# All four attention projections moved into the opening of a fused attention and expert kernel, and more of its transposes given to the DMA

### What does this kernel compute?

```python
query = einsum('bnc,dc->bnd', ctx, Wq) + bq          # 512 x 128, contraction 256
key   = einsum('bnc,dc->bnd', ctx, Wk) + bk
attention = softmax(einsum('bnd,bmd->bnm', query, key))
x = x + einsum('bln,bmn->blm', layernorm(x), attention)
y = layernorm(x)
top2 = top_k(einsum('bsd,ed->bse', y, W_gate), 2)     # 8 experts
shared = relu(y @ W_up.T) @ W_down.T
x = x + shared + softmax(top2).sum() * (y @ W_expert)
```

### Which lines change?

The context of batches 2 and 3 is loaded early. Their projections (`project_ahead`) run in batch 0, one before the first mix's second half and one behind it; their results lie in two new pairs of tiles until they are used, and the mixes of batches 1 and 2 are no longer interrupted. Attention tiles 2 and 3 of batch 0 and its y tiles 0 and 1 take the same way as all other tiles: ScalarE and VectorE write high and low parts in rows, and a DMA transpose turns them. Three matmuls of the second projection move into the first energies. The second half of the first xT goes from ScalarE to GpSimd, and half of the scaling of `wexp` from GpSimd to ScalarE.

```diff
@@ sync
             load_x(0)
             sp.dma_start(wexpg[:], Wexpg).then_inc(wexp_in, 16)
+            load_ctx(2)
             sp.dma_start(wup[:], WupT).then_inc(wup_in, 16)
+            for m in (2, 3):
+                sp.wait_ge(attn0_split, m - 1)
+                sp.dma_start_transpose(attnT[:, :, m * P:(m + 1) * P], attn[:, m, :]).then_inc(attnT0_in[m - 2], 16)
+            load_ctx(3)
             load_xT(1)
             sp.dma_start(wdown[:], WdownT).then_inc(wdown_in, 16)
...
@@ tensor
+            def project_ahead(b):
+                hi, lo = ctx_hi[b % 2], ctx_lo[b % 2]
+                pe.wait_ge(ctx_hi_ready, b - 1)
+                for i in range(2):
+                    if b == 3:
+
+                        pe.wait_ge(x2_ready, i + 1)
+                    for c in range(CT):
+                        pe.matmul(proj_bank(b, i)[:], wqk_hi[:, c, i, :], hi[:, c, :], start=(c == 0), stop=False)
+                        pe.matmul(proj_bank(b, i)[:], wqk_lo[:, c, i, :], hi[:, c, :], start=False, stop=False)
+                pe.wait_ge(ctx_split, b * CT)
...
                 high_part(0)
+
+                pe.wait_ge(ctx1a_hi_ready, 1)
+                second_high(wqk_hi, 0, 0, first=True)
+                second_high(wqk_lo, 0, 0)
+                second_high(wqk_hi, 0, 1, first=True)
                 pe.wait_ge(qk0_split, 2)
                 low_parts(0)
...
+            def mix_first():
+
+                pe.wait_ge(attnT0_in[0], 16)
+                for t in (0, 1):
+                    mix_product(t, slice(2 * P, 3 * P))
+                pe.wait_ge(attnT0_in[1], 16)
+                for t in (0, 1):
+                    mix_product(t, slice(3 * P, D)).then_inc(mix_ready, 1)
+                for t in (2, 3):
                     mix_product(t, slice(2 * P, D)).then_inc(mix_ready, 1)
...
             mix_product(1, slice(P, 2 * P))
-            turn_first(2)
-            turn_first(3)
             mix_product(2, slice(P, 2 * P))
             pe.wait_ge(exp_ready, 4)
             mix_product(3, slice(0, 2 * P))
-            mix_first((0, 1, 2, 3))
-            turn_y_first(0)
-            energies(1, (0, 1, 2))
-            turn_y_first(1)
-            energies(1, (3,))
+            project_ahead(2)
+            mix_first()
+            project_ahead(3)
+            energies(1, range(KT))
             expert(0, (0, 1))
...
             for b in (1, 2):
-                mix(b, (0, 1))
-                project(b + 1)
-                mix(b, (2, 3))
+                mix(b, range(LT))
@@ vector
+            scale_first(2)
             turned_low(1)
-            inverse_first(3)
-            statistics1(0, (1, 2, 3))
+            attn_low_first(2)
+            scale_first(3)
+            statistics1(0, (1,))
+            attn_low_first(3)
+            statistics1(0, (2, 3))
             variance1(0)
-            turned_low(2)
-            turned_low(3)
             qk_low(1)
+            qk_low(2)
             residual(0, 0)
             residual(0, 1)
+            y_low(0, 0)
             residual(0, 2)
-            y_turned_low(0)
+            y_low(0, 1)
+            qk_low(3)
+            y_low(0, 2)
             residual(0, 3)
-            y_turned_low(1)
```

More of the change, by code:

```diff
@@ L50, in build @@
         qk_lo = sb("qk_lo", [P, 2, L], PART)
+        qk2_hi = sb("qk2_hi", [P, 2, L], PART)
+        qk2_lo = sb("qk2_lo", [P, 2, L], PART)
+        qk3_hi = sb("qk3_hi", [P, 2, L], PART)
+        qk3_lo = sb("qk3_lo", [P, 2, L], PART)
         ex = sb("ex", [P, KT, D])
@@ L56, in build @@
         x2 = sb("x2", [P, LT, D])
-        y = sb("y", [P, 2, D])
         y_hl = sb("y_hl", [P, LT, 2 * D], PART)
@@ L125, in build @@
         wgate_scaled, wgate_hi_ready, wgate_split = sem("wgate_scaled"), sem("wgate_hi_ready"), sem("wgate_split")
+        wexp_b_scaled = sem("wexp_b_scaled")
         wexp_scaled, wexp_hi_ready, wexp_split = sem("wexp_scaled"), sem("wexp_hi_ready"), sem("wexp_split")
@@ L131, in build @@
         ctx_hi_ready, ctx0_split, ctx_split = sem("ctx_hi_ready"), sem("ctx0_split"), sem("ctx_split")
+        xT0b_hi_ready = sem("xT0b_hi_ready")
         xT_hi_ready, xT_split = sem("xT_hi_ready"), sem("xT_split")
@@ L142, in build @@
         attn_hi_ready, attn_split = sem("attn_hi_ready"), sem("attn_split")
+        row_scale0_ready = sem("row_scale0_ready")
+        attn0_hi_ready, attn0_split = sem("attn0_hi_ready"), sem("attn0_split")
+        attnT0_in = [sem(f"attnT0_in{m}") for m in (2, 3)]
         attnT_in = sem("attnT_in")
@@ L149, in build @@
         var2_ready, rstd2_ready, shift2_ready = sem("var2_ready"), sem("rstd2_ready"), sem("shift2_ready")
-        x2_centred, y_ready, y_hi_ready, y_split = (
-            sem("x2_centred"), sem("y_ready"), sem("y_hi_ready"), sem("y_split"))
-        y_turned, y_turned_hi, y_turned_split = sem("y_turned"), sem("y_turned_hi"), sem("y_turned_split")
+        x2_centred, y_hi_ready, y_split = sem("x2_centred"), sem("y_hi_ready"), sem("y_split")
         yT_in = [sem(f"yT_in{t}") for t in range(LT)]
@@ L168, in proj_bank @@
         def proj_bank(b, i):
-            return big[i] if b == 0 else big[6 + i] if b == 1 else big[4 + i]
+            return big[i] if b in (0, 3) else big[6 + i] if b == 1 else big[4 + i]
         def energy_bank(b, m):
@@ L185, in build, with qk_of @@
         first_parts = ((1, slice(0, L), proj_bank(0, 1)), (0, slice(0, P), big[3]), (0, slice(P, L), proj_bank(0, 0)))
[L187 to L193, removed]
+        def qk_of(b):
+            return ((qk_hi, qk_lo), (qk_hi, qk_lo), (qk2_hi, qk2_lo), (qk3_hi, qk3_lo))[b]
         halves = (slice(0, KT // 2), slice(KT // 2, KT))
@@ L232, in turn_y @@
                     sp.wait_ge(expert_ready, b * LT)
-                for t in range(LT) if b >= 1 else range(TURNED_Y, LT):
-                    sp.wait_ge(y_split, nth_sent(b, t))
+                for t in range(LT):
+                    sp.wait_ge(y_split, b * LT + t + 1)
                     sp.dma_start_transpose(yT[:, :, t * P:(t + 1) * P], y_hl[:, t, :]).then_inc(yT_in[t], 16)
@@ L256, in _ @@
                 load_x(b + 1)
-                if b + 2 < B:
-                    load_ctx(b + 2)
                 turn_attn(b + 1)
@@ L277, in product, with second_high, project_second_high @@
                 return mm
-            def project(b):
-                pe.wait_ge(ctx_split, b * CT)
-                hi, lo = ctx_hi[b % 2], ctx_lo[b % 2]
-                for i in range(2):
[L283 to L292, removed]
+            def second_high(w, c, i, first=False):
+                pe.matmul(proj_bank(1, i)[:], w[:, c, i, :], ctx_hi[1][:, c, :], start=first, stop=False)
+            def project_second_high():
+                second_high(wqk_lo, 0, 1)
+                pe.wait_ge(ctx1b_hi_ready, 1)
+                for i in range(2):
+                    second_high(wqk_hi, 1, i)
+                    second_high(wqk_lo, 1, i)
             def project_second_low():
@@ L300, in project_second_low @@
                     mm.then_inc(proj_ready, 1)
+            def project_ahead(b):
[8 more added lines that the diff above has]
+                pe.wait_ge(ctx_split, b * CT)
+                for i in range(2):
+                    for c in range(CT):
+                        mm = pe.matmul(proj_bank(b, i)[:], wqk_hi[:, c, i, :], lo[:, c, :],
+                                       start=False, stop=(c == CT - 1))
+                    mm.then_inc(proj_ready, 1)
             def energies(b, tiles):
-                pe.wait_ge(qk_split, b * 2)
+                pe.wait_ge(qk_split, 4 if b <= 2 else 6)
+                hi, lo = qk_of(b)
                 for m in tiles:
-                    if b == 1:
-                        pe.wait_ge(turned_split, KT)
-                    else:
+                    if b >= 2:
                         pe.wait_ge(out_ready, (b - 2) * LT + m + 1)
                     rows = slice(m * P, m * P + P)
-                    product(energy_bank(b, m)[:], lambda k: qk_hi[:, 0, rows], lambda k: qk_lo[:, 0, rows],
-                            lambda k: qk_hi[:, 1, :], lambda k: qk_lo[:, 1, :], 1).then_inc(energy_ready, 1)
+                    product(energy_bank(b, m)[:], lambda k: hi[:, 0, rows], lambda k: lo[:, 0, rows],
+                            lambda k: hi[:, 1, :], lambda k: lo[:, 1, :], 1).then_inc(energy_ready, 1)
             def project_first():
@@ L367, in turn_first @@
                 pe.wait_ge(attn_ready, m + 1)
-                if m >= 2:
-                    pe.wait_ge(turned_split, m - 1)
                 for k in range(KT):
@@ L372, in turn_first @@
                 mm.then_inc(turned_ready, 1)
[L374 to L379, removed]
             def mix_product(t, cols):
@@ L384, in mix_product @@
                                lambda k: attnT[:, k, cols], lambda k: attnT[:, KT + k, cols], KT)
-            def mix_first(tiles):
-                pe.wait_ge(turned_split, KT)
-                for t in tiles:
```

(135 more changed lines are left out.)

### What did one profiled run look like?

One profiled execution on the slowest core, in us unless ns is written; L12 is line 12 of the kernel. 1 busy time (PEld: TensorE's weight loads), 2 busy tenths in 40 slices (PEclk: granted clock), 3 DMA queues, 4 the chain that ended last, 5 costly groups with the idle time before them and its releaser, 6 DMA issues.

```text
span 202.3 us, 3071 instructions
## 1 busy us (share of the span) xinstructions
PE 197.8 (98%) x1140; PEld 98.5 (49%) x1140; DVE 129.3 (64%) x302; ACT 91.3 (45%) x153; POOL 64.1 (32%) x67
## 2 busy tenths in 40 slices
PE   7899999999999999999999999999999999999995
PEld 2359864444444444454444444454444444544444
DVE  2678899899722878678822588686854693136323
ACT  4688797699100445846400254757600541044000
POOL 1498898639920212000950123000640330000000
PEclk9999999999999999999999999999999999999999
DMA  6999203974252052892072122795002047100023
GB/s 223 335 428 407 118 5 60 303 178 86 81 230 104 0 103 56 256 264 54 2 259 104 52 52 57 151 257 113 3 24 80 17 88 178 33 0 0 3 104 104
DMA packets 32511, 25.12 MB, mean 124 GB/s; under 512 B 28016, under 2 KB 28400, under 8 KB 31216
## 3 DMA queue, kind: packets, MB, share of 16 engines
q1 hardware_dynamic: 32496, 24.93, 42.0%
HBM read 13.91 MB, written 4.19 MB: 89 GB/s over the span
## 4 chain that ended last, share of the span: by engine, by line
PE 87%; DVE 8%; DMA 2%; ACT 1%; issue 0%; SPq 0%; DVEq 0%; ACTq 0%
PE big L274 27%; PE big L276 27%; PE big L275 27%; DMA ctx_sb<-in_ctxT 2%; DVE wup_lo L812 1%; DVE row_max L735 1%; DVE stats L789 1%; DVE x L786 1%; PE big L371 1%; PE big L319 1%; DVE y_hl L800 1%; PE big L431 1%; DVE yT L806 1%; PE big L433 1%; PE big L349 1%; DVE qk_lo L722 1%
## 5 line engine op out<-in xcount | busy, mean ns | idle before, releaser
L598 ACT ACTIVATE x<-x,neg_mean 128x512 f32<-128x512 f32 x16 | 11.5, 720 | 56.7 <-DVE neg_mean L795 56.7
L974 POOL TENSOR_TENSOR rstd<-var,minus_half 128x1 f32<-128x1 f32 x16 | 11.7, 733 | 53.5 <-DVE neg_mean L795 53.4
L962 POOL TENSOR_TENSOR xT_lo<-xT_sb,xT_hi 128x1024 f16<-128x1024 f32 x8 | 16.9, 2133 | 35.2 <-ACT xT_hi L551 35.2
L856 DVE SCALAR_TENSOR_TENSOR base<-big,base 128x512 f32<-128x512 f32 (+2 forms) x18 | 11.4, 631 | 23.8 <-PE big L276 23.8
L275 PE MATMUL big<-attnT,xT_hi 128*128 128x512 f16 (+2 forms) x84 | 26.5, 323 | 0.0
L276 PE MATMUL big<-attnT,xT_lo 128*128 128x512 f16 (+2 forms) x84 | 26.5, 323 | 0.0
L274 PE MATMUL big<-attnT,xT_hi 128*128 128x512 f16 (+2 forms) x84 | 26.4, 323 | 0.0
L274 PE MATMUL big<-wdown_hi,hT_hi 128*128 128x512 f16 (+2 forms) x72 | 25.2, 355 | 0.0
L275 PE MATMUL big<-wdown_lo,hT_hi 128*128 128x512 f16 (+2 forms) x72 | 25.2, 355 | 0.0
L276 PE MATMUL big<-wdown_hi,hT_lo 128*128 128x512 f16 (+2 forms) x72 | 25.2, 355 | 0.0
L274 PE MATMUL big<-yT,wup_hi 128*128 128x512 f16 x64 | 24.3, 379 | 0.2 <-DVE wup_lo L812 0.2
(11 more groups left out here) (136 smaller groups left out, 345.2 us busy)
## 6 DMA issues: line engine op xcount, KB each, us to landing
x_sb<-in_x SPq DMA_DIRECT2D x4, 1024.0 KB, 5.5
out<-base SPq DMA_DIRECT2D x15, 256.0 KB, 2.4
xT_sb<-in_xT SPq DMA_DIRECT2D x3, 1024.0 KB, 4.7
ctx_sb<-in_ctxT SPq DMA_DIRECT2D x4, 512.0 KB, 5.6
wexpg<-in_Wexpg SPq DMA_DIRECT2D x1, 1040.0 KB, 11.9
xT_sb<-in_xT SPq DMA_DIRECT2D x2, 512.0 KB, 7.5
wup<-in_WupT SPq DMA_DIRECT2D x1, 1024.0 KB, 13.9
wdown<-in_WdownT SPq DMA_DIRECT2D x1, 1024.0 KB, 9.1
```

What stands on the lines that cost most here:

```text
L598: nc.scalar.activation(x2[:, t, :], x2[:, t, :], ACT.Identity, bias=neg_mean2[:, b, t:t + 1]).then_inc(x2_centred, 1)
L856: nc.vector.scalar_tensor_tensor(out=base[:, t, cols], in0=to[:, cols], scalar=1 / W_SCALE**2, in1=base[:, t, cols], op0=ALU.mult, op1=ALU ...
L962: nc.gpsimd.tensor_tensor(xT_lo[:, half, :], xT_sb[:, half, :], xT_hi[:, half, :], ALU.subtract).then_inc(xT_split, 1)
L974: nc.gpsimd.tensor_tensor(rstd2[:, b, t:t + 1], var2[:, b, t:t + 1], minus_half[:, 0:1], ALU.pow).then_inc(rstd2_ready, 1)
```

### How long did it take before?

| what | value |
|---|---|
| profiled execution, its own time | 204.49 us |
| its span | 202.3 us |
| TensorE busy | 197.8 us (98%) |
| VectorE / ScalarE / GpSimd busy | 129.3 / 91.3 / 64.1 us |
| TensorE's share of the chain that ended last | 87% |
| TensorE's waits, all that the trace lists | 1.2 us (start), 0.5 us (qk_lo), 0.2 us (wup_lo) |

### What was predicted before the run?

TensorE, busy 98% of the span, was taken to bound the kernel. Turns of 1.76 us plus a filled wait of 0.49 us gave 2.25 us; less about 0.85 us of waits, 1.4 us: 203.2 us, range 202.3 to 204.7.

### What happened to the run time?

New time over old: 0.9935, so faster.

The kernel after took 203.36 us, the median of six runs (203.16 to 203.64), against 204.66 us before: a ratio of 0.9935 with a 95% interval of 0.9918 to 0.9952, or 1.30 us less. The profiled execution took 203.16 us, its span is 201.4 us, 0.9 us shorter than before.

What follows compares the result with a forecast made beforehand.

Steps and rivals of the forecast that it cites:

- What is taken away: On TensorE: sixteen fp32 transposes of attention and y tiles, 1.76 us, and the filled qk_lo wait, 0.49 us; together 2.25 us.
- Only matmul time taken away, or a wait added or filled, moves the end.: Whole kernel: TensorE is busy 98% of the span and waits 0.7 us in all once started, so it sets the time.
- About 0.85 us given back as waits: In the opening: VectorE, GpSimd and ScalarE are nearly full, so about 0.85 us of the 2.25 us returns as TensorE waits.
- about 1 us: Before the up product: TensorE waits about 1 us for wup_lo, overlapping the possible wait for attention tile 3.
- Up to 0.8 us of waiting for attention tile 3: First mix of batch 0: turned tiles land 3.3 us after issue, about when needed; tile 3 may cost up to 0.8 us.
- should just arrive: Batch 0's y tiles, 3.1 us from issue to landing, just arrive behind the projection and the energies.
- VectorE has two more pairs of qk_lo: VectorE in the opening: two more pairs, 1.40 us each, before the maxima of batch 1, with wup_lo behind those.
- After batch 0 everything has slack: Behind batch 0: everything has slack; the projections of batches 2 and 3 cost the same where they now stand.

### Why was the prediction right?

The forecast was 203.2 us, the measured time 203.36 us. The main cause: TensorE got through the first mix of batch 0 sooner, because eight fp32 transposes of attention tiles and a wait of 0.49 us for qk_lo are gone from in front of it. VectorE's work from the first residual to wup_lo hangs on that mix and sets when the up product begins. With only the TensorE time of the attention turns put back the kernel took 204.25 us, 0.89 us more; with only the three filling matmuls moved back, 204.05 us; with the TensorE time of all the turns and the wait put back, 204.59 us against 204.53 us before.

One part of the forecast's closeness is luck. Of the 1.30 us that the time fell, only 0.95 us lie between the first and the last instruction (median spans of 202.5 and 201.55 us); the other 0.35 us lie outside, where no row shows what takes them, and the prediction had no term for them. Inside the span the two causes are worth somewhat more than 0.95 us, and the rest of the change takes some of it back: with all the TensorE time put back the median span was 202.8 us, against 202.4 us before in the same series.

- **What is taken away: 1.76 us of turns and 0.49 us of waiting, together 2.25 us.** Near as an account of TensorE. With half of wup_lo (the low part of W_up, which VectorE makes) left out of both kernels, so that VectorE no longer holds the up product, they lie 2.23 us apart by their medians (204.14 and 201.91 us) and 2.05 us by their median spans. The wait was read too small: from start to start it took 0.66 us.
- **"Only matmul time taken away, or a wait added or filled, moves the end."** Too simple: of the time taken away only the part ahead of the first residual counted. With the TensorE time of the two y turns (0.88 us) put in again behind the mix the kernel took 203.35 us, no more than without, since a wait absorbs it.
- **About 0.85 us given back as waits.** Right in place, and in size for the most part: TensorE waits 0.84 us for wup_lo where "about 1 us" was forecast, and without half of wup_lo the up product starts 0.97 us sooner and the kernel takes 201.91 us. That the size came out is in part luck, for it does not follow from the terms that were named. Two more pairs of qk_lo on VectorE, 2.80 us, would end wup_lo at 39.12 + 2.80 = 41.92 us; TensorE, later by two projections and earlier by the savings, would come at 39.17 + 5.18 - 2.25 = 42.10 us and wait for nothing; a wait for attention tile 3 would move both. In the run wup_lo ended at 43.40 us.
- **Up to 0.8 us of waiting for attention tile 3.** Wrong: there is none. The projection put ahead of the second half of the mix runs to the mix's start at 22.82 us without a gap. Tile 3 lands at about 22.9 us, and the mix, which takes tile 2 first, needs it from 24.16 us on. The prediction had no term for this order, which sets the first residual 0.70 us later.
- **The y tiles "should just arrive".** Not quite: TensorE waits 0.27 us for the last one before the gates. That costs nothing while wup_lo ends later; with half of wup_lo left out it is what remains.
- **VectorE has two more pairs of qk_lo, 1.40 us each, before wup_lo.** Right, but only one of them lengthens its stretch from the first residual to wup_lo, which grew from 16.27 to 18.37 us by that pair and an idle 0.76 us. The other is done before the first residual, for which VectorE waits 0.31 us even so.
- **"After batch 0 everything has slack."** The runs agree: from the up product to the last matmul the kernel takes 5.19 us less, and the two projections moved out of there are 5.18 us of matmuls. Moving them gained nothing by itself (204.59 us with all the TensorE time put back).

The Trainium skill, page "Perfetto Trace Analysis", section "Optimization Strategy", says that a kernel can have several regimes with different most-contended engines, and that one should look for the gaps on the engine in question and for what ends them. This case agrees: TensorE is 98% busy over the span, but its longest gap once it has started, 0.84 us and ended by VectorE, decides what work taken from it is worth.

### What carries over to other kernels?

Time taken from the busiest engine is gained only up to the next place where it meets an engine that is nearly as full. Before adding up savings, find the chain on that other engine, see where it starts and where it is waited for: savings ahead of its start count in full (0.89 us here for eight transposes), savings between its start and the wait count for nothing, as far as the wait outlasts them (203.36 us without the same eight, 203.35 us with them). Putting dummy work of the same size at either place tells the two apart in one run each.

### What did the runs show of the hardware?

- Eight fp32 transposes of 128x128 hold TensorE for 0.88 us, 0.11 us each, back to back. The Trainium skill, page "TensorE: Matmul & The Clock Gate", section "Part 4: PE-mode transpose", gives about 390 ns for one 128x128 bf16 transpose in isolation and about 275 ns in a kernel. This trace has 0.27 us as the duration of a single row, near the second figure though in fp32; what turns in a row take is the distance of their starts, well under half of that.
- The first matmuls vary from one execution to the next, as the timelines below show, first of the kernel before, then of the one after. Before, the first two matmuls of the first projection start 0.22 us apart, after, 0.42 us, although the granted clock reads 1.00 (the 2.4 GHz level) in both; the first energies start at 8.17 us and at 8.45 us, and at 8.56 us with everything put back. That is 0.3 to 0.4 us, as much as a third of the gain. It goes with the execution and not with the kernel: in the profiles of the kernel after with half of wup_lo left out, and of the one with the three matmuls moved back, the first energies start at 8.20 us.

```profile
5.36 0.39 PE L319 MATMUL big<-ctx_hi,wqk_hi 128*128 128x512 f16 x1
5.58 0.38 PE L319 MATMUL big<-ctx_hi,wqk_lo 128*128 128x512 f16 x1
```

```profile
5.42 0.63 PE L335 MATMUL big<-ctx_hi,wqk_hi 128*128 128x512 f16 x1
5.84 0.42 PE L335 MATMUL big<-ctx_hi,wqk_lo 128*128 128x512 f16 x1
```

- The time outside the span differs between the two kernels by about 0.3 us: time less span has a median of 2.16 and 2.08 us in two series of the kernel before (22 and 23 executions) and 2.12 us with half of wup_lo left out of it (twelve), against 1.78 us in the kernel after. No run shows what takes it.
